# Softmax sums inverted in the attention phase, and projection groups interleaved

## The diff under test

In phase A the groups' order becomes a mixture of the three kinds; the places of ln, split and turn in the list (by group number) stay. In phase B the sums of 4 heads x 512 are gathered from 4 of the 128 partitions into a compact 128x16 tile by a DMA, inverted by VectorE seven score tiles after the evacuation, and stored as 4 rows of 512. In phase C the load spreads each row over 32 partitions, and the reciprocal there is gone.

```diff
-A_GROUPS = [("qk", k) for k in range(QK)] + [("v", t) for t in range(TT)] + [("gate", k) for k in range(2 * TT)]
+A_LAYOUT = "qk gate qk v qk gate qk gate qk v qk gate qk gate v qk gate qk v qk gate gate".split()
+A_GROUPS = [(kind, A_LAYOUT[:n].count(kind)) for n, kind in enumerate(A_LAYOUT)]
...
-RELOAD_AT = 3
+RELOAD_AT, INVERT_AT = 3, 7
...
+                        if s[0] == INVERT_AT:
+                            put(s[1], "invert", s[2])
+                        if s[0] == INVERT_AT + 1:
+                            put(s[1], "inverse", s[2])
...
-                        sp.dma_start(sum_dram[g // B, :, col], sraw[:, qb % 2, :]).then_inc(ctx_stored[qb % 2], 16)
+                        wait(sp, inverted, g * NQB + qb - 1)
+                        sp.dma_start(sums_in[:, qb % 2, :], sraw[0:P:DH, qb % 2, :]).then_inc(gathered[qb % 2], 16)
+                    if kind == "inverse":
+                        qb = s[0]
+                        wait(sp, inverted, g * NQB + qb + 1)
+                        col = slice(g % B * T + qb * TB, g % B * T + (qb + 1) * TB)
+                        sp.dma_start(inv_dram[g // B, :, col].rearrange("h (j i) -> h j i", j=DH),
+                                     rsum[:, qb % 2, :]).then_inc(inverse_stored[qb % 2], 16)
...
+                        wait(act, gathered[qb % 2], 16 * (n // 2))
                         nc.scalar.activation(sraw[:, qb % 2, :], p_sum[:, :], ACT.Copy).then_inc(raw_done, 1)
...
+                    if kind == "invert":
+                        qb = s[0]
+                        n = g * NQB + qb
+                        wait(dve, gathered[qb % 2], 16 * (n // 2 + 1))
+                        wait(dve, inverse_stored[qb % 2], 16 * (n // 2))
+                        nc.vector.reciprocal(rsum[:, qb % 2, :], sums_in[:, qb % 2, :]).then_inc(inverted, 1)
...
-                sp.dma_start(sraw[:, g, :], sum_dram[g, :, col]).then_inc(raw_in[g], 16)
+                sp.dma_start(inv[:, g, :], inv_dram[g, :, col].unsqueeze(1).broadcast_to([G, DH, TB])).then_inc(raw_in[g], 16)
...
-                nc.vector.reciprocal(sraw[:, g, :], sraw[:, g, :]).then_inc(inverted, 1)
-                dve.wait_ge(inverted, k + 1)
-                nc.vector.tensor_tensor(craw[:, g, :], craw[:, g, :], sraw[:, g, :], ALU.mult).then_inc(scaled, 1)
+                nc.vector.tensor_tensor(craw[:, g, :], craw[:, g, :], inv[:, g, :], ALU.mult).then_inc(scaled, 1)
```

More of the change, by code:

```diff
@@ L704, in group_schedule @@
                             put(s[1], "store", s[2])
-                        if s[0] >= RELOAD_AT and s[2] == NQB - 1:
+                        if s[0] == INVERT_AT:
+                            put(s[1], "invert", s[2])
+                        if s[0] == INVERT_AT + 1:
+                            put(s[1], "inverse", s[2])
+                        if RELOAD_AT <= s[0] <= RELOAD_AT + NQB and s[2] == NQB - 1:
                             put(s[1], "reload", s[0] - RELOAD_AT)
-                    norms = [s for s in norms if s[0] < RELOAD_AT + NQB]
+                    norms = [s for s in norms if s[0] <= INVERT_AT]
             if x == "M":
@@ L730, in group_schedule, with phase_b @@
     return out
-def phase_b(nc, c, q_dram, k_dram, v_dram, ctx_dram, sum_dram, wo_pairs):
+def phase_b(nc, c, q_dram, k_dram, v_dram, ctx_dram, inv_dram, wo_pairs):
     sched = group_schedule()
@@ L758, in phase_b @@
         sraw = sb("sraw", [P, 2, TB], F32)
+        sums_in = sb("sums_in", [P, 2, G * TB // P], F32)
+        rsum = sb("rsum", [P, 2, G * TB // P], F32)
         p_max = [ps(f"p_max{i}", [P, TB], F32) for i in range(M_BANKS)]
@@ L770, in phase_b @@
         values_done, tile_added, sums_done = sem("values_done"), sem("tile_added"), sem("sums_done")
-        raw_done = sem("raw_done")
+        raw_done, inverted = sem("raw_done"), sem("inverted")
+        gathered = [sem(f"gathered{s}") for s in range(2)]
+        inverse_stored = [sem(f"inverse_stored{s}") for s in range(2)]
         merged = [sem(f"merged{s}") for s in range(2)]
@@ L833, in _ @@
             for s in range(2):
-                sp.wait_ge(ctx_stored[s], 32 * (NGROUP * NQB // 2))
+                sp.wait_ge(ctx_stored[s], 16 * (NGROUP * NQB // 2))
+                sp.wait_ge(inverse_stored[s], 16 * (NGROUP * NQB // 2))
         @block.gpsimd
@@ L914, in body @@
                         wait(act, values_done, g * N_V + step_of(qb, end) + 1)
-                        wait(act, ctx_stored[qb % 2], 32 * (n // 2))
+                        wait(act, ctx_stored[qb % 2], 16 * (n // 2))
                         nc.scalar.activation(craw[:, qb % 2, :], p_val[:, :], ACT.Copy).then_inc(raw_done, 1)
                         wait(act, sums_done, g * N_U + unit_of(qb, end) + 1)
+                        wait(act, gathered[qb % 2], 16 * (n // 2))
                         nc.scalar.activation(sraw[:, qb % 2, :], p_sum[:, :], ACT.Copy).then_inc(raw_done, 1)
@@ L1050, in _, with phase_c @@
             over_groups(body)
-def phase_c(nc, c, x, g_dram, ctx_dram, sum_dram, out):
+def phase_c(nc, c, x, g_dram, ctx_dram, inv_dram, out):
     wo = c["w_out"]
@@ L1060, in phase_c @@
         craw = sb("craw_in", [P, HKV, TB], F32)
-        sraw = sb("sraw_in", [P, HKV, TB], F32)
+        inv = sb("inv_in", [P, HKV, TB], F32)
         cx = sb("cx", [P, 2, 2, HKV, TB], F16)
@@ L1069, in phase_c @@
         stored = [sem(f"out_stored{t}") for t in range(TT)]
-        inverted, scaled, high_done, rest_done = sem("inverted"), sem("scaled"), sem("c_high"), sem("c_rest")
+        scaled, high_done, rest_done = sem("scaled"), sem("c_high"), sem("c_rest")
         group_done, gated, res_done = sem("c_group_done"), sem("gated"), sem("res_done")
@@ L1119, in scale_unit @@
             def scale_unit(nb, g):
-                k = nb * HKV + g
                 dve.wait_ge(raw_in[g], 32 * (nb + 1))
-                nc.vector.reciprocal(sraw[:, g, :], sraw[:, g, :]).then_inc(inverted, 1)
-                dve.wait_ge(inverted, k + 1)
-                nc.vector.tensor_tensor(craw[:, g, :], craw[:, g, :], sraw[:, g, :], ALU.mult).then_inc(scaled, 1)
+                nc.vector.tensor_tensor(craw[:, g, :], craw[:, g, :], inv[:, g, :], ALU.mult).then_inc(scaled, 1)
             def rest_unit(nb, g):
@@ L1184, in program @@
     ctx_dram = nc.dram_tensor("contexts", [HKV, P, NTOK], F32, kind="Internal").ap()
-    sum_dram = nc.dram_tensor("exp_sums", [HKV, P, NTOK], F32, kind="Internal").ap()
+    inv_dram = nc.dram_tensor("sum_inverses", [HKV, G, NTOK], F32, kind="Internal").ap()
     wo_pairs = nc.dram_tensor("wo_pairs", [P, 2, KC, E], F16, kind="Internal").ap()
@@ L1240, in program @@
         nc.disable_value_cache = True
-        phase_b(nc, c, q_dram, k_dram, v_dram, ctx_dram, sum_dram, wo_pairs)
+        phase_b(nc, c, q_dram, k_dram, v_dram, ctx_dram, inv_dram, wo_pairs)
         nc.disable_value_cache = False
-        phase_c(nc, c, x, g_dram, ctx_dram, sum_dram, out)
+        phase_c(nc, c, x, g_dram, ctx_dram, inv_dram, out)
 def kernel(**inputs):
```

## The computation

```python
xn = layernorm(x)                                   # x: 2 x 2048 x 1024, f32
q, k, v = xn @ Wq.T, xn @ Wk.T, xn @ Wv.T           # 32 query heads, 8 key/value heads of 32
q, k = rope(q), rope(k)
scores = where(causal, q k^T / sqrt(32), -max)      # 4 query heads share one key/value head
ctx = softmax(scores) @ v
s = ctx @ Wo.T
g = silu(xn @ (qw * sw).T + bias)                   # qw: 1024 x 1024 integers from -128 to 127
return x + s * g
```

## The kernel as it stood

| | us |
|---|---|
| median of 3 runs | 3203.47 |
| profiled execution | 3203.67 |
| its span | 3201.9 |
| TensorE (PE) busy | 2903.7 (91%) |
| VectorE (DVE) busy | 2445.2 (76%) |
| ScalarE (ACT) busy | 1724.0 (54%) |
| GpSimd (POOL) busy | 1298.5 (41%) |

### Its profile

How to read it: one execution, slowest core, us unless ns; L and a number is a source line. 1 busy time by engine, 2 the same in 40 slices (tenths; PEclk the granted TensorE clock), 3 DMA queues, 4 the chain that set the end, 5 groups by cost and what they waited for, 6 DMA issues and landing times. The chain is left out here.

```text
span 3201.9 us, 83920 instructions
## 1 busy us (share of the span) xinstructions
PE 2903.7 (91%) x34400; PEld 1340.9 (42%) x34400; DVE 2445.2 (76%) x5449; ACT 1724.0 (54%) x3092; POOL 1298.5 (41%) x1211
## 2 busy tenths in 40 slices
PE   4499999899988999999999999999999998578888
PEld 3254444454441444444444444444444443233333
DVE  8657555765538889888898888888888881788885
ACT  3221222222220988898889888988898889100000
POOL 1010111001110866786678666866686668000000
PEclk7699999999995999999999999999999999788889
DMA  5212222122123344544453445344534444655552
GB/s 236 79 50 83 85 88 74 53 91 84 57 71 99 75 103 102 114 90 103 102 121 88 98 103 125 89 93 103 128 88 90 103 101 95 203 201 189 200 184 86
DMA packets 180484, 346.33 MB, mean 108 GB/s; under 512 B 56832, under 2 KB 101888, under 8 KB 167552
## 3 DMA queue, kind: packets, MB, share of 16 engines
q1 hardware_dynamic: 161664, 223.40, 22.2%
q0 software_dynamic: 13824, 100.67, 15.7%
q10 hardware_dynamic: 4608, 16.78, 1.3%
HBM read 143.13 MB, written 96.47 MB: 75 GB/s over the span
## 5 line engine op out<-in xcount | busy, mean ns | idle before, releaser
L908 ACT ACTIVATE prob<-p_sc,exp_scale 128x512 f32<-128x512 f32 (+3 forms) x2560 | 1389.9, 632 | 261.5 <-PE p_sc L1010 250.8
L943 DVE TENSOR_REDUCE mpart<-p_max 128x1 f32<-128x512 f32 x1536 | 958.0, 682 | 106.7 <-PE p_max L997 101.8
L997 PE MATMUL p_max<-ks,qs 96*32 96x512 f16 (+3 forms) x10240 | 853.2, 358 | 30.7 <-DMA qs<-q_pairs 17.2
L1010 PE MATMUL p_sc<-qs,ks 98*32 98x512 f16 (+3 forms) x10240 | 840.6, 349 | 8.5 <-ACT prob L908 7.1
L1025 PE MATMUL p_val<-prob,vs 128*32 128x512 f32 (+3 forms) x5120 | 582.6, 529 | 6.1 <-POOL prob L854 4.9
L946 DVE CUSTOM_DVE_ANT_0 p_max<-p_max,future 128x128 f32<-128x128 f32 (+3 forms) x1024 | 478.1, 515 | 94.5 <-PE p_max L997 93.7
L875 POOL TENSOR_TENSOR total<-prob 128x512 f32<-128x512 f32 x384 | 478.8, 1281 | 129.3 <-ACT prob L908 127.9
L875 POOL TENSOR_TENSOR psum<-prob 128x512 f32<-128x512 f32 x384 | 492.8, 1423 | 43.4 <-DMA total<-psum 36.6
L997 PEld LDWEIGHTS p_max<-ks,qs 96*32 96x32 f16 x10240 | 281.6, 96 | 488.2 <-DVE mpart L943 228.4
L1112 PE MATMUL out_acc<-w_out,cx 128*128 128x512 f16 x1536 | 362.5, 399 | 106.1 <-DVE cx L1128 106.1
L1010 PEld LDWEIGHTS p_sc<-qs,ks 98*32 98x32 f16 x10240 | 282.2, 95 | 412.1 <-ACT prob L908 256.9
(11 more groups left out here) (87 smaller groups left out, 1977.5 us busy)
## 6 DMA issues: line engine op xcount, KB each, us to landing
total<-psum POOLq DMA_DIRECT2D x96, 1024.0 KB, 7.9
qs<-q_pairs SPq DMA_DIRECT2D x192, 128.0 KB, 4.2
xin<-in_x SPq DMA_DIRECT2D x32, 512.0 KB, 5.0
q_pairs<-pair SPq DMA_DIRECT2D x64, 256.0 KB, 2.6
gate<-gout SPq DMA_DIRECT2D x64, 256.0 KB, 2.0
contexts<-craw SPq DMA_DIRECT2D x64, 256.0 KB, 2.2
exp_sums<-sraw SPq DMA_DIRECT2D x64, 256.0 KB, 3.7
sraw_in<-exp_sums SPq DMA_DIRECT2D x64, 256.0 KB, 3.1
```

Source lines behind the costliest of these rows:

```text
L908: nc.scalar.activation(prob[:, step % P_GEN, h, o:TB], p_sc[n % S_BANKS][:, o:TB], ACT.Exp, scale=c["exp_scale"][:, 0:1]).then_inc(exp_don ...
L943: nc.vector.reduce_max(into, bank[:, 0:TB], AX.X).then_inc(max_taken, 1)
L997: ins = nc.tensor.matmul(p_max[n % M_BANKS][w:w + DH, 0:width], qs[u][0:KD, qb, h, t * P + w:t * P + w + DH], ks[u][0:KD, cb * TB:cb * TB ...
L1010: ins = nc.tensor.matmul(p_sc[n % S_BANKS][w:w + DH, o:TB], ks[u][0:KS, kt * P + w:kt * P + w + DH], qs[u][0:KS, qb, h, o:TB], start=True, ...
```

## Timing with the edit

The edit saved 2.3% of the run time.

The kernel after takes 3130.39 us (median of 4 runs, 3129.44 to 3134.73), the kernel before 3203.97 us beside it (4 runs): a ratio of 0.977, with a 95% interval of 0.9754 to 0.9785. The profiled execution took 3130.74 us, its span is 3129.0 us. The forecast of 3092 us (3060 to 3128) is missed: two thirds of the expected gain came.

What follows compares the result with a forecast made beforehand. The prediction took VectorE to hold the output phase and TensorE the attention. It summed 3203 - 85 (output phase) - 30 (projections) + 4 (attention's end) to about 3092 us, with 3060 to 3128 us in 8 cases of 10.

Steps and rivals of the forecast that it cites:

- VectorE holds the output phase: Output phase: VectorE busy 51.3 of 60 us against TensorE's 47.5; its 64 reciprocals cost 214.1 us.
- without the reciprocals TensorE sets the pace: Output phase: VectorE falls to about 24 us per block, so TensorE bounds it at 41.7 us per block.
- Eight blocks at 41.7 us and 2 us of border: Output phase: 41.7 us of matmuls plus 2 us border wait per block, against 58.5 us; gain 80 to 90 us.
- an opening paced by loads: Start of the output phase: loads set the pace there, allowed for within the 80 to 90 us gain; no separate size.
- The mixed order gives 30 us net in the projections: Projections: spreading the query/key groups evens out VectorE and gains 30 us net.
- 58 us of waits: Projections: TensorE's waits of 7.09 and 1.16 us ahead of the transposes, over seven blocks, were expected to go.
- 4 us per block: Projections: the first transpose comes some 4 us earlier than its input, expected to cost about 4 us per block.
- The attention loses about 4 us: End of the attention phase: a gather and a store in sequence add about 4 us, with a few more allowed.
- hides the 64 inversions: Attention: TensorE bounds it, and 64 small reciprocals and their transfers fit into VectorE's idle 12%.
- the feared cost of 3.7 us each (237 us): Attention: each inversion holds VectorE and TensorE 3.7 us, giving about 3325 us; given little weight, slower overall 2%.

## Review

### Why the prediction was wrong

The change makes the kernel 73.6 us faster, 3130.39 against 3203.97 us, mainly because VectorE no longer inverts 64 tiles of 128x512 at 3.35 us each in the output phase. With the inversion moved and the projections in their old order the kernel took 3142.07 us: 62.4 us come from there, 11.7 us from the mixed order. The forecast was a gain of 111 us, some 38 us too much.

- *VectorE holds the output phase, and without the reciprocals TensorE sets the pace.* The first half was right. TensorE's wait for scaled contexts fell from 106.1 to 53.4 us, and its matmuls took 347.9 instead of 362.5 us at a higher granted clock; together 67.3 us, and the phase itself got 67.6 us shorter. The second half failed: the loads set the pace.
- *Eight blocks at 41.7 us and 2 us of border instead of 58.5 us each, and an opening paced by loads: 80 to 90 us of gain.* This is the first failed term: the new loads were given the speed of the old ones. The new load reads 4 rows and repeats each 32 times, with the 4 as the outermost count. In the opening 144 and 146 GB/s moved where the old loads moved 245 and 393. A unit (512 KB, the spread inverses and the context of one key/value head for a block) came every 3.5 to 3.9 us, and two blocks took 92.2 us, 46.1 each. With one load per row, same bytes, the kernel took 3094.79 us, its blocks 42.4 us with a border of 0.38 us; with two rows per load 3285.80 us, 64.9 us per block and 6.2 us per unit; with a plain load of the same size 3086.26 us. The form of the load costs 36 to 44 us, against 17.4 us missing in this phase. That the shortfall is the smaller one is luck: 58.5 less 43.7 us over eight blocks is 118 us, so the forecast must have taken some 30 us off for the opening, for which it gave no row. With one load per row the phase took 356.7 us, 100 us less than before, more than was forecast.
- *Why the outermost count.* A load is shared among as many DMA engines as its outermost count gives. The number of DMA packets in flight at a time, counted from their starts and durations in the traces, shows it for 4 and 2: in the opening exactly 4 during 48% of the time and never fewer with 4 rows, exactly 2 during 62% of the time and never fewer with 2 rows, and never under 15 with plain loads. The rates agree. The busiest engine then carries 80 KB of a unit with 4 rows and 144 KB with 2 (its part of the spread tile and a sixteenth of the context), so 21 to 23 GB/s in both, 80 / 3.9 to 80 / 3.5 and 144 / 6.2; for a block it is an estimated 1024 KB in 46.1 us and 1536 KB in 64.9 us, 22 and 24 GB/s. The plain loads moved 397 GB/s, 25 GB/s for each of 16. That an engine takes about one packet at a time is read from these counts; the records do not name the engine. The Trainium skill, page "DMA: Bandwidth & Descriptors", section "Why a DMA increments its semaphore by 16 and not by 1", states it as a rule: the number of engines is the largest up to 16 that divides the slowest dimension of both sides. The Trainium skill, same page, section "Rules for kernel authors", adds that an outermost dimension of under 16 confines the whole DMA to at most that many engines. The packet counts and timings of 4, 2 and 32 in the outermost place agree with it.
- *The mixed order gives 30 us net in the projections: 58 us of waits go, 28 us come.* The second failed term; the projections got 14.8 us shorter and the stretches beside them 4.2 us longer. Both sizes were off. The 58 us took the two waits of one block, 7.09 and 1.16 us, for each of seven; the trace before has 48 us, since the first block waits 3.66 us and only two others have a second wait, of 0.94 and 1.16 us. All of these are gone. But for the new wait ahead of the first transpose 4 us per block was taken, and it is 6.4 us (38.6 us in six blocks). The 4 us is what comes out if the layer norm starts 8 us into a block, as it did before; it starts 12 us into it, because its loads of x queue behind the last stores of the block before, and the mixed order puts other stores between those of the gate. With these loads issued a block earlier the kernel took 3078.95 us, and the wait was 0.0. So one late load took back most of what ending the old waits gave. How much of the old waits was the run of ten query/key groups is not shown: before, too, VectorE stood idle for x, 102.6 us in six blocks, and earlier loads in the old order were not run.
- *The attention loses about 4 us and hides the 64 inversions.* The inversions are hidden: the small reciprocals of 128x16 take 0.247 us each, and the gather before them kept VectorE idle three times of 64, so the feared cost of 3.7 us each (237 us) did not come. That the 4 us nearly fit is luck: they were meant for the phase's end, and the stretch from there to the first output matmul got only 0.3 us longer, while the attention itself got 5.0 us longer. What those 5.0 us consist of was not isolated.

The shortfalls add up: 17.4 us in the output phase, 19.4 us in the projections with the stretches beside them, and 1.3 us in the attention and behind it make 38.1 us.

### What to carry to other kernels

When a load replaces a plain one, look at the outermost count of its access pattern before pricing it by bytes: here one row spread over 32 partitions per load was fast (3094.79 us), four rows in one load were slow (3130.39 us), two slower still (3285.80 us). And when work is reordered so that an engine no longer lags, follow the new first consumer back to its load, and through the queue that issues it: a load behind a store that waits for the end of the block is late by construction.

### What the runs showed of the hardware that was not expected

- A phase can be held by DMA at a mean DMA share of 0.71, and of 0.48 with two rows per load, while plain loads ran at 1.04. A mean over 16 engines hides a few that are full; the count of packets in flight shows them, 4 and 2 for much of the opening.
- The blocked DMAs showed on the issuing queue: issuing a context load took mostly 2.5 to 6 us instead of 0.43 us, and the chain of waits then named SyncE's queue as the bottleneck.
- Reading the same 2 KB row 32 times over, with one load per row, reached 311 GB/s at a share of 1.03, where rows read once reached 397 GB/s at 1.04. The two are different stretches; in one and the same, 2754 to 2760 us, it was 300 GB/s at 1.05 against 404 at 1.03. What else was moving in them differs, so this is no price of rereading alone.
- Ending the waits of 38.6 us in the projections, by earlier loads of x, gave 13 us beyond their length (51.4 us in all), with the granted clock at 1.00 instead of 0.97.
